# Four steps of TensorE's list in the steady rounds of a two-layer recurrent kernel, in another order

### What is the reference?

```python
xn = _layernorm(x)
s = _L0_attn_ref(xn, ...)        # RWKV6: y_t = r_t (S + u k_t v_t), S = decay_t S + k_t v_t, per head of 64
g = _silu(_L0_ffn_ref(xn, ...))  # silu(x Wg) * (x Wu), the 2 largest of each 4 kept, then Wd
x = x + s * g
xn = _layernorm(x)
s = _L1_attn_ref(xn, ...)        # SSD, chunks of 32 per head; in it:
#   scores = einsum('znid,znjd->znij', Cc, Bc) * L
#   y_diag = einsum('znij,znjh->znih', scores, Xc)
#   states = einsum('znj,znjd,znjh->zndh', decay_states, Bc, Xc)
#   S      = A_chunk * S + states, chunk after chunk
#   y      = y_diag + einsum('znid,zndh,zni->znih', Cc, S_prev, exp(cs))
g = _silu(_L1_ffn_ref(xn, ...))  # silu(x Wg) * (x Wu), then Wd
x = x + s * g
```

### Which lines change?

In the steady rounds' list of TensorE, `project_p(a, 3, "u")` moves ahead of `scores(0)`, so that both score groups stand together behind the fourth pair; and `outputs()` (the first layer's y) moves ahead of `states()` (the second layer's chunk states). Nothing else changes: banks, fills, the other engines' lists and the amount of work are as before.

```diff
@@ -1608,11 +1608,11 @@
                     project_p(a, 2, "u")
                     chunk_states()
                     project_p(a, 3, "g")
+                    project_p(a, 3, "u")
                     scores(0)
-                    project_p(a, 3, "u")
                     scores(1)
+                    outputs()
                     states()
-                    outputs()
                     within()
                     across()
                     ffn_n(b, 0)
```

### What does the profiler show before the change?

How to read it: one execution, slowest core, us unless ns; L and a number is a source line. 1 busy time by engine, 2 the same in 40 slices (tenths; PEclk the granted TensorE clock), 3 DMA queues, 4 the chain that set the end, 5 groups by cost and what they waited for, 6 DMA issues and landing times.

```text
span 785.4 us, 17445 instructions
## 1 busy us (share of the span) xinstructions
PE 761.7 (97%) x6924; PEld 620.3 (79%) x6924; DVE 511.8 (65%) x1185; ACT 323.7 (41%) x643; POOL 76.3 (10%) x85
## 2 busy tenths in 40 slices
PE   5988999999999999999999999999999999999997
PEld 3766678887788778887788868888688877888786
DVE  3877578736787277954787467874578737786143
ACT  1322564225732367214662147511564125731470
POOL 6101011000111011000110001100011100101020
PEclk9879999999999999999999999999999999999999
DMA  8700220004000140001300023000310014000220
GB/s 290 296 2 14 104 47 3 0 29 132 18 3 1 42 136 2 2 1 68 109 2 2 3 68 109 2 1 16 122 42 3 1 33 144 2 2 1 81 68 15
DMA packets 33803, 39.53 MB, mean 50 GB/s; under 512 B 20320, under 2 KB 27840, under 8 KB 32064
## 3 DMA queue, kind: packets, MB, share of 16 engines
q1 hardware_dynamic: 33728, 38.36, 15.2%
HBM read 32.00 MB, written 6.36 MB: 49 GB/s over the span
## 4 chain that ended last, share of the span: by engine, by line
PE 93%; DVE 4%; issue 1%; ACT 1%; DMA 0%; POOL 0%; DVEq 0%; SPq 0%; ACTq 0%; POOLq 0%
PE psum L1212 76%; PE psum L1295 4%; PE psum L1372 2%; PE psum L1387 2%; PE psum L1261 1%; PE psum L1272 1%; PE psum L1398 1%; PE psum L1552 1%; PE psum L1333 1%; PE psum L1340 1%; PE psum L1321 1%; PE psum L1536 1%; PE psum L1468 0%; DMA X<-in_x 0%; DVE hid L883 0%
## 5 line engine op out<-in xcount | busy, mean ns | idle before, releaser
L499 ACT ACTIVATE BC<-psum 64x256 f32<-64x256 f32 x128 | 81.0, 633 | 20.5 <-PE psum L1212 18.8
L1212 PE MATMUL psum<-xnT,sb_f_gate 128*128 128x256 f32 x256 | 67.0, 407 | 0.8 <-ACT xnT L512 0.8
L1212 PE MATMUL psum<-xnT,sb_f_up 128*128 128x256 f32 x256 | 62.5, 386 | 0.0
L1212 PE MATMUL psum<-xn1T,sb_n_gate 128*128 128x256 f32 x256 | 61.3, 383 | 0.0
L1212 PE MATMUL psum<-xn1T,sb_n_up 128*128 128x256 f32 x256 | 60.5, 379 | 0.0
L1212 PEld LDWEIGHTS psum<-xnT,sb_f_gate 128*128 128x128 f32 x256 | 48.8, 200 | 12.6 <-DVE mixed_k L784 2.7
L1212 PEld LDWEIGHTS psum<-xn1T,sb_n_up 128*128 128x128 f32 x256 | 48.7, 190 | 6.5
L1212 PEld LDWEIGHTS psum<-xnT,sb_f_up 128*128 128x128 f32 x256 | 47.1, 190 | 8.0 <-issue 0.7
L1212 PEld LDWEIGHTS psum<-xn1T,sb_n_gate 128*128 128x128 f32 x256 | 47.4, 190 | 6.4
L1212 PE MATMUL psum<-sb_f_down,hid 128*128 128x256 f32 x224 | 49.5, 379 | 0.0
L1212 PE MATMUL psum<-sb_n_down,hidB 128*128 128x256 f32 x224 | 49.5, 379 | 0.0
(11 more groups left out here) (192 smaller groups left out, 1524.7 us busy)
## 6 DMA issues: line engine op xcount, KB each, us to landing
cs_row<-cs_dram SPq DMA_DIRECT2D x8, 1024.0 KB, 5.4
x_dram<-gate SPq DMA_DIRECT2D x8, 512.0 KB, 2.7
cs_half<-cs_dram SPq DMA_DIRECT2D x16, 256.0 KB, 6.0
hidB<-x_dram SPq DMA_DIRECT2D x8, 512.0 KB, 7.1
X<-in_x SPq DMA_DIRECT2D x9, 256.0 KB, 2.8
x<-in_x SPq DMA_DIRECT2D x8, 256.0 KB, 2.6
out_tokens<-thFB SPq DMA_DIRECT2D x8, 256.0 KB, 2.1
sb_w_rkvgo<-in_w_rkvgo SPq DMA_DIRECT2D x1, 1280.0 KB, 6.3
```

What stands on the lines that cost most here:

```text
L499: ins = a_.activation(cols[:, par, 2 * pair:2 * pair + 2, :], src[64 * par:64 * par + 64, :, s, :], ACT.Identity)
L1212: ins = t_.matmul(ps(t, name)[first_row:first_row + rows, col:col + n], w, x, start=(k == 0), stop=(k == len(ws) - 1))
```

### How long did it take before?

| what | before |
|---|---|
| median of three runs | 786.83 us (783.3 to 787.57) |
| the profiled execution: time, span | 787.11 us, 785.4 us |
| TensorE (PE) busy | 761.7 us, 97% |
| VectorE (DVE) busy | 511.8 us, 65% |
| ScalarE (ACT) busy | 323.7 us, 41% |
| chain that ended last | PE 93%, DVE 4%, issue 1%, ACT 1% |

### Did it help?

Change in run time: +0.89%.

The changed kernel takes 794.82 us (median of eight executions, 789.98 to 796.5), the kernel before 787.63 us (median of eight, 783.3 to 789.7). The ratio is 1.0089, 95% interval 1.0057 to 1.0121: slower by 0.9%, or 7.2 us.

What follows compares the result with a forecast made beforehand. TensorE was taken to bound the steady rounds, without idle time around the change. Bank wait 1.0, saved tile changes −0.2 and chunk-state wait 0.1 gave 0.9 us a round, about 6 us over seven: 786.8 to 792.5 us, range 788.5 to 797.0.

Steps and rivals of the forecast that it cites:

- slower by over 0.5%: Whole kernel: the case that the changed kernel is slower by over 0.5%, given a chance of 0.70.
- The main cause: First layer's FFN, steady rounds: "up" right behind "gate" waits until VectorE's state update frees bank 1, +1.0 us a round.
- The size of that term: Fourth gate product to score groups' end: +1.0 us a round for the bank wait, 0.2 us credited for dropped tile changes.
- two score groups in a row: TensorE's score groups: a change from full tiles to 64-row ones and back is dropped, saving 0.2 us a round.
- The second layer's late chunk states: Ahead of the across-chunk products: TensorE waits for VectorE's copy and six dependent steps, 0.1 to 0.2 us a round.
- No new wait further on: After the section: VectorE's sparsification starts about 1 us later, TensorE moves by nearly as much, so no new wait there.
- The sum: Steady rounds: 1.0 − 0.2 + 0.1 = 0.9 us a round, by seven about 6 us, giving about 792.5 us.
- The way to the other side: Most rounds: kv bank free earlier, only saved tile changes remain, 0.2 to 0.3 us a round, ending near 785 us.

### Why was the prediction right?

The kernel became 0.9% slower (794.82 us against 787.63) mainly because in each of seven steady rounds TensorE stands 0.83 us ahead of the fourth "up" product of the first layer's FFN, for a PSUM bank that VectorE still reads. Predicted were 792.5 us in a range of 788.5 to 797.0, and slower by over 0.5% as the likeliest case. The mechanism was forecast; three sizes in the sum were off. The steps one by one:

- **The main cause: the fourth up product came too early for its PSUM bank.** Forecast was that VectorE's state update, which frees the bank that the first layer's chunk states share with "up", ends about 1 us after TensorE is ready. Right: TensorE stands 0.83 us in each of the seven steady rounds (5.8 us in all), and starts 0.05 us after the update's end. With "up" moved alone and the rest as before the kernel took 792.06 us (ratio 1.0058, interval 1.0029 to 1.0087), with the same wait. With the changed order kept and the chunk states in another bank the wait was gone and the kernel took 789.35 us instead of 794.82; the order of before with these banks took 786.59, no clear difference from before. In the old order a score group stood between gate and up and covered this time. The kernel guards whole banks, and both fills take all 512 f32 columns of all 128 partitions. The Trainium skill, in PSUM — Partial Sum Buffer, section PSUM bank collisions raise a hardware error, says to guard PSUM by bank and quadrant, or more simply by bank, and not by address. No run here shows a collision; what the trace shows is the price of two users with unlike release times in one bank, 0.83 us of idle time a round.

- **The size of that term.** Forecast was +1.0 for the wait and −0.2 for two score groups in a row, +0.8 in sum. Measured up to the end of the score groups is +0.70 a round, made of +1.10 for the wait and −0.40 for the grouping. The kernel with the changed order and the chunk states in another bank, which has no wait, shows the two apart: from the fourth gate product to the end of the score groups 5.54 us there, 6.64 us in the change, 5.94 us before. Both parts were taken too small, and the errors nearly cancel, which is luck. The Trainium skill, in TensorEngine Tiling (Array Packing), section Tiling Modes, says that changing the tiling mode drains TensorE. The trace agrees in direction: two score groups apart take 1.09 and 1.10 us from start to start, together 1.98 us; eight 128x256 matmuls of 128-row tiles take 1.92 us between two 64-row groups, and 1.73 us between two groups of 128-row tiles. These differences make the 0.40 us; that draining is their reason was not tested apart.

- **The second layer's late chunk states.** With the first layer's outputs ahead of them, they come just one step before their use. Forecast was a wait of 0.1 to 0.2 us ahead of the across-chunk products, since only the within-chunk products (2.13 us) lie beside VectorE's chain of about 2.1 us. Right in kind: 0.18 us of idle time in each round. But the part from the score groups' end to the second layer's FFN grew by 0.27 us, where the sum had 0.1: from start to start of the two products it is 2.30 us after and 2.06 before. With the outputs moved alone the wait is 0.35 us and this part +0.27 as well; the kernel took 790.78 us (ratio 1.0033, 1.0010 to 1.0056).

- **No new wait further on.** VectorE's sparsification starts 11.94 us behind the fourth gate product, before 10.90: 1.04 us later, as forecast, and the products that need it find it done. In the round shown the following stretch, second layer's FFN gate to its down product, takes 26.88 us after and 26.86 us before. Right for the sparsification. But in the last three rounds TensorE stands 0.17 to 0.26 us ahead of that gate product, without a named releaser; the forecast had nothing there. They lift the lengthening from 0.97 us in the round shown to 1.11 in the mean of seven.

- **The sum.** Forecast was 0.9 us a round, measured 0.97 in the round shown and 1.08 from round to round. By seven, 0.9 makes 6.3 us and 793.1 us in all; the forecast rounded that down to 792.5. It also counted from 786.83 us, and the median of more executions of the kernel before was 787.63. The rest to 794.8 is the size of the terms.

- **The way to the other side** was that in most rounds the bank would be free earlier. It isn't: the wait is 0.83 us in all seven.

### What carries over to other kernels?

On an engine that never waits, a reordering can hardly bring more than the changes of tile shape that it saves (0.40 us a round here), but it can uncover every release that was only just in time: read the other engine's end times against the new start times, bank by bank, before moving a step. Where a neat order runs into such a release, look first at which buffers share a bank; here another table of fills took away 5.5 us of the 7.6 by which the change stood above the kernel before (787.26 us in the median of 31), with no instruction moved. And a step whose result goes through a serial chain on another engine (six dependent steps, 1.87 us) wants as early a place as possible, not one beside its user.

### What was not expected?

- Two score groups back to back and two FFN products back to back saved 0.40 us a round together, twice the estimate of 0.2.
- Without the wait for the bank (changed order, chunk states in another bank), VectorE became the next limit in the same section: from the first scores (407.03 us) to the end of the chunk chain (413.12 us) it is idle for 0.2 us in all, and TensorE's within-chunk and across-chunk products start 0.1 us behind its steps. That takes back about 0.3 us. As much again goes to a stop ahead of the last two across-chunk products. So the section is 0.20 us longer there than before in that round, though nothing is listed as idle ahead of "up" or "across"; in the one round without the stop it is 12.01 us, 0.12 less than the mean before.
- Stops of 0.1 to 0.6 us without a named releaser, at the last across-chunk products or the gate product behind them, come in the three kernels in which "up" was moved, and in none of the three in which it wasn't. Each ends 1.2 to 1.6 us after a 16 KB packet of the instruction queue landed. Their cause stays open: these three are also the ones whose first round was profiled at the full clock (0.999 and 1.000 in the mean, the others 0.988 to 0.991), and no run tells the two apart.
- The profile put waits for VectorE's chunk chain down to "issue". The end of the chain, 0.10 and 0.11 us ahead of the start in two kernels, tells what they are.
- In one execution of the same first round TensorE's clock was granted at 0.84 and 0.82 between 20 and 60 us, in another at 1.00; the first steady round's transpose came 3.9 us apart. This spreads the times of every kernel here by some microseconds: the executions of the kernel before at a mean clock of 0.999 lie between 783.32 and 785.08 us, those of the change at the same clock at 789.98 and 790.81: 5 to 7 us more, near the 7.2 us between the medians. What sets the clock down was not tried.
